# Attention with its channels contracted as 128 plus 64 rows, two groups of tokens at a time

## What was changed

The four weights of attention lie in SBUF as 128 rows of channels 0 to 127, and beside them the remaining 64 rows twice, in partitions 0 to 63 and 64 to 127. The turned inputs have the same form: xT holds 128 rows, and xR the remaining 64, of even groups in partitions 0 to 63 and of odd groups in 64 to 127. Keys, queries, values and the output projection are filled for two groups at once, in both banks: first the 64-row parts of both groups in turns, in two row groups of TensorE, and then the 128-row parts. Fills of positions also come in pairs, one pair of heads after the other. The steps of all fills are given in tables; maxima and turned heads come ahead of the weighting and all others after it. The start uses four banks, two of them those of E, and has no filler matmuls between positions.

```diff
@@ -281,49 +283,67 @@
-    turn_step = lambda quad, g: PER_QUAD * quad + 4 * g + 4 + LAG + 1
+    turn_step = lambda quad, g: PER_QUAD * quad + 4 * g + 4 + LAG + 2
+    EARLY = ("nm", "turn")
+    IMAGES = ((0, 2), (1, 3), (4, 6), (5, 7))
+    V_STEPS = ((1, 5, 11, 15), (47, 49, 55, 56))
+    REL_STEPS = ((), (3, 7, 9, 13), (25, 27, 28, 29), (41, 43, 44, 45), (57, 59, 60, 61), (73, 75, 76, 77))
+    XT_STEPS = (17, 19, 23, 31)
+    Q_STEPS = ((21, 33), (69, 71))
+    K_STEPS = ((35, 37), (36, 39))
+    BACK_STEPS = ((51, 53, 65, 67), (95, 99, 103, 107))
+    OUT_STEPS = ((54, 63, 79, 81), (100, 101, 107, 108))
 
     at_step = {s: [] for s in range(START, STEPS)}
 
     def put(s, kind, c, a, b):
         at_step[s].append((kind, c, a, b))
-    for g in range(DUOS + 1):
-        for kt in range(2 * (g < DUOS)):
-            put(START, "xT", 0, g, kt)
-        for kt in range(2 * (g > 0)):
-            put(START, "k", 0, kt, g - 1)
-    for slab in range(2):
-        for g in range(DUOS):
-            put(START, "q", 0, slab, g)
-    for k in range(2 * len(LINES)):
-        put(START, "rel", 0, k // len(LINES), k % len(LINES))
-    for jj in range(CHUNK):
-        put(2 * jj + 2, "v", 0, jj, 0)
-    for s in range(UNITS):
-        if s % BATCH == 0 and s > 0:
-            put(s, "nm", 0, s // BATCH - 1, 0)
-    put(UNITS, "nm", 0, BATCHES - 1, 0)
-    for k in range(2 * len(LINES)):
-        put(2 * k + 1, "rel", 0, 2 + k // len(LINES), k % len(LINES))
-    for quad in range(2, ALL_QUADS):
-        for k in range(2 * len(LINES)):
-            put(PER_QUAD * (quad - 1) + LAG + k, "rel", quad // QUADS, 2 * (quad % QUADS) + k // len(LINES), k % len(LINES))
-    for c in range(1, NCH):
-        first = (c - 1) * QUADS * PER_QUAD
-        for k in range(2 * DUOS):
-            put(first + 17 + k // 2, "xT", c, k // 2, k % 2)
-            put(first + 27 + k, "k", c, k % 2, k // 2)
-            put(first + 32 + k, "q", c, k // DUOS, k % DUOS)
-        for jj in range(CHUNK):
-            put(first + 2 * PER_QUAD + 2 * jj + 2 + LAG, "v", c, jj, 0)
+    def put_groups(s, kind, c, a, gg):
+
+        for g in range(2):
+            put(s, kind, c, a, 2 * gg + g)
+
+    def put_pairs(s, quad, line):
+
+        for pr in range(2):
+            put(s, "rel", quad // QUADS, 2 * (quad % QUADS) + pr, line)
+
+    for gg in range(DUOS // 2):
+        for g in range(2 * gg, 2 * gg + 2):
+            for kt in range(2):
+                put(START, "xT", 0, g, kt)
+        for half in range(2):
+            put_groups(START, "k", 0, half, gg)
+        put_groups(START, "q", 0, 0, gg)
+    for line in range(len(LINES)):
+        put_pairs(START, 0, line)
+    for gg in range(DUOS // 2):
+        put_groups(START, "q", 0, 1, gg)
+    for m in range(BATCHES):
+        put((m + 1) * BATCH, "nm", 0, m, 0)
     for quad in range(ALL_QUADS):
+        for line, s in enumerate(REL_STEPS[quad]):
+            put_pairs(s, quad, line)
         for g in range(DUOS):
             put(turn_step(quad, g), "turn", quad // QUADS, quad % QUADS, g)
-            if quad % QUADS == QUADS - 1:
-                for h in range(2):
-                    put(turn_step(quad, g) + 1, "back", quad // QUADS, g, h)
-                    put(turn_step(quad, g) + 2 + h, "o", quad // QUADS, 2 * g + h, 0)
+    for g, s in enumerate(XT_STEPS):
+        for kt in range(2):
+            put(s, "xT", 1, g, kt)
+    for half in range(2):
+        for gg in range(DUOS // 2):
+            put_groups(Q_STEPS[half][gg], "q", 1, half, gg)
+            put_groups(K_STEPS[half][gg], "k", 1, half, gg)
+    for c in range(NCH):
+        for g, s in enumerate(BACK_STEPS[c]):
+            for kt in range(2):
+                put(s, "back", c, g, kt)
+        for k, images in enumerate(IMAGES):
+            for jj in images:
+                put(V_STEPS[c][k], "v", c, jj, 0)
+                put(OUT_STEPS[c][k], "o", c, jj, 0)
+    for s in range(START, STEPS):
+        at_step[s].sort(key=lambda f: f[0] not in EARLY)
 
...
+    at_start = len(at_step[START])
+    bank_of = [n % 4 if n < at_start else n % 2 for n in range(len(fills))]
+    before = [max((m for m in range(n) if bank_of[m] == bank_of[n]), default=None) for n in range(len(fills))]
...
-        xT = sb("xT", [KC, 2, CT])
+        xT = sb("xT", [P, CT])
+        xR = sb("xR", [P, CT // 2])
...
-        onT = sb("onT", [KC, 2, DUO])
+        onT = sb("onT", [P, 2, DUO])
+        onR = sb("onR", [P, DUO])
         bank = ps("bank", [P, 2, 512])
-        S = ps("S", [T, 2, 512])
-        E = ps("E", [T, 2, 512])
+        S = ps("S", [P, 2, 512])
+        E = ps("E", [P, 2, 512])
         O = ps("O", [P, 2, 512])
+
+        def bank_at(n):
+
+            return bank[:, bank_of[n]] if bank_of[n] < 2 else E[:, bank_of[n] - 2]
...
             if kind == "xT":
-                eng.activation(xT[:, b, a * DUO:(a + 1) * DUO], src[0:KC, 0:DUO], ACT.Copy).then_inc(done, 1)
+                if b == 0:
+                    eng.activation(xT[:, a * DUO:(a + 1) * DUO], src[:, 0:DUO], ACT.Copy).then_inc(done, 1)
+                else:
+                    r, at = a % 2 * REST, a // 2 * DUO
+                    eng.activation(xR[r:r + REST, at:at + DUO], src[r:r + REST, 0:DUO], ACT.Copy).then_inc(done, 1)
...
-                eng.activation(onT[:, b], src[0:KC, 0:DUO], ACT.Copy).then_inc(done, 1)
+                if b == 0:
+                    eng.activation(onT[:, a % 2], src[:, 0:DUO], ACT.Copy).then_inc(done, 1)
+                else:
+                    r = a % 2 * REST
+                    eng.activation(onR[r:r + REST], src[r:r + REST, 0:DUO], ACT.Copy).then_inc(done, 1)
...
@@ -494,11 +531,15 @@
             for s in range(STEPS):
                 if 0 <= s - LAG < UNITS:
                     exps(s - LAG)
+                for n in numbers[s]:
+                    if fills[n][0] in EARLY:
+                        empty(act, "act", n)
                 w = (s - LAG - 2) // 2
                 if s % 2 == 0 and 0 <= w < UNITS // 2 and w % 2 == 1:
                     heads_out(w)
                 for n in numbers[s]:
-                    empty(act, "act", n)
+                    if fills[n][0] not in EARLY:
+                        empty(act, "act", n)
 
...
             def fill(n):
                 kind, c, a, b = fills[n]
-                if n >= 2:
-                    emptied(pe, n - 2)
-                dst = bank[:, n % 2]
+                if before[n] is not None:
+                    emptied(pe, before[n])
+                dst = bank_at(n)
                 if kind == "xT":
                     pe.wait_ge(s_xn, c * DUOS + a + 1)
+                    part = slice(0, P) if b == 0 else slice(P, C) if a % 2 == 0 else slice(C - P, C)
                     for j in range(4):
-                        ins = pe.transpose(dst[0:KC, j * T:(j + 1) * T], xn[:, 4 * a + j, b * KC:(b + 1) * KC], chip.ident[0:T, 0:T])
-                elif kind == "q":
-                    emptied(pe, number["xT", c, b, 1])
-                    rows = min(P, C - a * P)
-                    for kt in range(2):
-                        ins = pe.matmul(dst[0:rows, 0:DUO], chip.wq[:, kt, a * P:a * P + rows], xT[:, kt, b * DUO:(b + 1) * DUO],
-                                        start=kt == 0, stop=kt == 1)
-                elif kind == "k":
-                    emptied(pe, number["xT", c, b, 1])
-                    for kt in range(2):
-                        ins = pe.matmul(dst[0:KC, 0:DUO], chip.wk[:, kt, a * KC:(a + 1) * KC], xT[:, kt, b * DUO:(b + 1) * DUO],
-                                        start=kt == 0, stop=kt == 1)
-                elif kind == "v":
-                    emptied(pe, number["xT", c, a // 2, 1])
-                    for t in range(2):
-                        for kt in range(2):
-                            ins = pe.matmul(dst[0:T, t * C:(t + 1) * C], xT[:, kt, (2 * a + t) * T:(2 * a + t + 1) * T], chip.wv[:, kt],
-                                            start=kt == 0, stop=kt == 1)
+                        ins = pe.transpose(dst[0:part.stop - part.start, j * T:(j + 1) * T], xn[:, 4 * a + j, part], chip.ident[0:T, 0:T])
...
-                elif kind == "back":
+                else:
                     emptied(pe, number["turn", c, QUADS - 1, a])
+                    part = slice(0, P) if b == 0 else slice(P, C) if a % 2 == 0 else slice(C - P, C)
                     for j in range(4):
-                        ins = pe.transpose(dst[0:KC, j * T:(j + 1) * T],
-                                           on[:, 4 * a + j].rearrange("p h d -> p (h d)")[:, b * KC:(b + 1) * KC], chip.ident[0:T, 0:T])
-                elif kind == "o":
-                    g, h = divmod(a, 2)
-                    emptied(pe, number["back", c, g, 1])
+                        ins = pe.transpose(dst[0:part.stop - part.start, j * T:(j + 1) * T],
+                                           on[:, 4 * a + j].rearrange("p h d -> p (h d)")[:, part], chip.ident[0:T, 0:T])
```

(151 more changed lines are left out.)

## The program it belongs to

```python
qkv = x.reshape(B, HW, C) @ qkv_w + qkv_b            # B 16, HW 196, C 192
q, k, v = split into 12 heads of 16
attn = einsum('bqd,bkd->bqk', q * scale, k)
rel_h = einsum('bhwc,hkc->bhwk', r_q, Rh)            # 14 lines
rel_w = einsum('bhwc,wkc->bhwk', r_q, Rw)            # 14 columns
attn = softmax(attn + rel_h[:, :, :, :, None] + rel_w[:, :, :, None, :])
out = (attn @ v) @ proj_w + proj_b
```

## Where the time went without the edit

| | before |
|---|---|
| median of three runs | 2577.99 us (2574.08 to 2584.17) |
| the profiled execution | 2572.3 us, span 2570.5 us |
| TensorE (PE) busy | 2395.9 us (93%) |
| VectorE (DVE) busy | 1199.7 us (47%) |
| ScalarE (ACT) busy | 967.6 us (38%) |
| granted TensorE clock, mean | 0.978 |
| attention's matmuls into the banks: turned inputs L567 | x192, 248 ns median |
| output projection L604 | x384, 326 ns median |
| positions L617 | x4032, 253 ns median |
| scores L637, turned scores L649 | x2304 each, 347 and 330 ns mean |

### Profiler output for the unedited kernel

One profiled execution on the slowest core, in us unless ns is written; L12 is line 12 of the kernel. 1 busy time (PEld: TensorE's weight loads), 2 busy tenths in 40 slices (PEclk: granted clock), 3 DMA queues, 4 the chain that ended last, 5 costly groups with the idle time before them and its releaser, 6 DMA issues. The chain is left out here.

```text
span 2570.5 us, 60101 instructions
## 1 busy us (share of the span) xinstructions
PE 2395.9 (93%) x22987; PEld 2002.8 (78%) x22988; DVE 1199.7 (47%) x2805; ACT 967.6 (38%) x1610; POOL 488.3 (19%) x557
## 2 busy tenths in 40 slices
PE   6999999999898999999999899999999999899994
PEld 4767776899778996767766899998776766799993
DVE  4655655322553444655555522226465564722224
ACT  2344453343011443344443245440445453133331
POOL 2100000443100111100000433433010101334341
PEclk9999999999997999999999999999999999999997
DMA  5000005111103002000005121114000001511114
GB/s 146 2 8 9 11 7 165 62 40 47 35 0 110 17 12 63 2 9 8 12 5 165 50 77 40 39 36 127 17 9 8 8 9 37 164 37 38 40 40 128
DMA packets 67335, 118.17 MB, mean 46 GB/s; under 512 B 10088, under 2 KB 58430, under 8 KB 65878
## 3 DMA queue, kind: packets, MB, share of 16 engines
q1 hardware_dynamic: 52346, 84.95, 12.0%
q0 software_dynamic: 13920, 28.34, 3.5%
q10 hardware_dynamic: 896, 2.41, 0.3%
HBM read 72.16 MB, written 23.79 MB: 37 GB/s over the span
## 5 line engine op out<-in xcount | busy, mean ns | idle before, releaser
L1146 PE MATMUL pH_f<-xT_f,own_f 96*128 96x128 f32 (+3 forms) x4224 | 502.3, 275 | 2.0 <-DVE xT_f L1227 2.0
L1146 PEld LDWEIGHTS pH_f<-xT_f,own_f 96*128 96x128 f32 (+1 forms) x4224 | 487.2, 191 | 2.9 <-DVE xT_f L1227 2.9
L486 ACT ACTIVATE pt_a<-E_a 98x784 f32<-98x784 f32 x288 | 237.4, 824 | 385.3 <-PE E_a L649 385.3
L1155 PE MATMUL pY_f<-w,hT_f 128*128 (+1 forms) x2112 | 372.8, 326 | 3.0 <-DVE y_f L1238 3.0
L519 DVE TENSOR_REDUCE nm_a<-S_a 98x4 f32<-98x784 f32 x288 | 280.0, 972 | 197.7 <-PE S_a L637 192.4
L1155 PEld LDWEIGHTS pY_f<-w,hT_f 128*128 128x128 f32 (+1 forms) x2112 | 337.6, 185 | 4.2 <-issue 4.2
L1198 ACT ACTIVATE hT_f<-pH_f 128x384 f32<-128x384 f32 (+1 forms) x352 | 168.2, 478 | 455.2 <-PE pH_f L1146 455.2
L637 PE MATMUL S_a<-ka_a,qa_a 64*98 64x196 f32 x2304 | 263.7, 347 | 22.4 <-DVE qa_a L415 12.8
L1238 DVE TENSOR_TENSOR y_f<-pY_f,b 128x192 f32<-128x192 f32 (+1 forms) x176 | 62.9, 357 | 399.8 <-PE pY_f L1155 395.2
L649 PE MATMUL E_a<-qa_a,ka_a 64*98 64x196 f32 x2304 | 243.8, 330 | 2.1 <-ACT pt_a L486 2.1
L637 PEld LDWEIGHTS S_a<-ka_a,qa_a 64*98 64x98 f32 x2304 | 169.1, 161 | 93.5 <-issue 58.6
(11 more groups left out here) (190 smaller groups left out, 2994.7 us busy)
## 6 DMA issues: line engine op xcount, KB each, us to landing
w<-in_L_w_dram SPq DMA_DIRECT2D x6, 4608.0 KB
got_f<-expert_rows_out SPq DMA_DIRECT2D x40, 294.0 KB
ka_a<-onehot SPq DMA_DIRECT2D x6, 1568.0 KB
ka_a<-kT_a SPq DMA_DIRECT2D x72, 98.0 KB, 2.9
expert_rows_in<-xn SPq DMA_DIRECT2D x3, 2352.0 KB
rel<-in_L_rel_dram SPq DMA_DIRECT2D x3, 1792.0 KB
w<-in_L_w_dram SPq DMA_DIRECT2D x2, 1728.0 KB
res<-in_x_dram SPq DMA_DIRECT2D x4, 588.0 KB
```

Source lines behind the costliest of these rows:

```text
L486: act.activation(pt[:, u % 4], E[:, :, 0:DUO], ACT.Exp).then_inc(s_exp, 1)
L1146: ins = pe.matmul(pH[:, k % 2, g, j * rows:(j + 1) * rows], own[0:kk, k % 2, kt, f:f + P], xT[0:kk, k % 2, kt], start=kt == 0, stop=kt == 1)
L1155: ins = pe.matmul(pY[:, 0:C], hT[:, k % 2, j], w2[:, bass.ds(e * (KF * C) + j * C, C)], start=j == 0, stop=j == KF - 1)
```

## Timing with the edit

Change in run time: -2.4%.

| | before | after |
|---|---|---|
| median | 2576.03 us (2568.66 to 2584.17, 4 runs) | 2513.76 us (2509.02 to 2517.12, 4 runs) |
| ratio | | 0.9764, 95% interval 0.9738 to 0.9790 |
| profiled span | 2570.5 us | 2507.2 us |

The account below looks back on a forecast made before the run. The prediction took TensorE's queue to bound attention, as long as VectorE and ScalarE keep up: 55 us from the contraction plus 16 us from the starts make 71, less 5 for new waits, giving 2512 us, range 2478 to 2555.

Parts of the forecast that it names:

- the sum: Whole kernel: 55 us from the contraction and 16 us from the starts, together 71 us, less 5 us for new waits.
- TensorE's queue bounds attention: Three attention stages: TensorE, busy nine tenths or more, sets the pace; work taken from its queue saves its full length.
- The saving: Contraction of 192 channels, all attention stages: each pair of fills falls from 2.64 to 2.07 us; 96 pairs give 55 us.
- The start: Start of each attention stage: 16 us in all from faster positions, besides its pairs' share of the contraction's 55 us.
- the 14 us of the contraction: Starts of the three stages: 8 pairs of fills each, at 0.57 us a pair, part of the contraction's 55 us.
- The other term: Positions at each start: without filler and with four banks, the period falls from 1.94 to VectorE's 1.26 us; 16 us.
- New waits: Attention: two fills in one step put two evacuations ahead of the next row maximum; 5 us taken off the gain.

## Looking back

### Why the time came out as forecast, and where the sum did not

The main cause: two groups' 64-row parts of the contraction run side by side in two row groups of TensorE. With them put in one row group for queries, keys and values (72 of 96 pairs of fills) and everything else left as changed, the kernel took 2572.77 us, 0.9977 of the time before, in place of 0.9764. So with that part taken away 55 us of the 62 are gone, and all else that changed was worth 7 us. In the trace the 64-row part of a pair takes 0.74 us side by side and 1.39 one after the other, 0.65 less.

The Trainium skill, page "TensorEngine Tiling (Array Packing)", section "Theoretical Speedup", gives up to two times for a contraction of at most 64 rows. Here the trace agrees: 1.39 to 0.74 is 1.9 times.

Point by point:

- TensorE's queue bounds attention: held. In the steps of the kernel before TensorE was busy for 296.5 of 306.3 us, and what left its queue in the contraction left the steps: with the side-by-side runs taken away, the steps of a stage became 10.0 to 10.4 us longer, 0.63 to 0.65 for each of the 16 pairs among them.
- The saving was forecast at 0.57 us a pair, from 2.64 to 2.07, 55 us in all. The 64-row part was priced well (0.75 from the scores, 0.74 measured), but the saving differs with the place. In the steps, where a single fill had stood between other instructions and taken 1.38 to 1.48 us, a pair took 2.21, about 0.65 less than two such fills. In the starts, fills had followed one another. The third start before the change, and a pair of its keys after the change:

```profile
1801.86 5.43 PE L577 MATMUL bank_a<-xT_a,wk 96*96 96x392 f32 x16
1807.13 11.00 PE L572 MATMUL bank_a<-xT_a,wq 96*128 96x392 f32 x32
1818.06 0.28 PE L617 MATMUL bank_a<-qT_a,rel 32*32 32x112 f32 x1
...
1749.40 0.91 PE L634 MATMUL bank_a<-xR_a,wk 64*96 64x196 f32 x8 [0.67 <-ACT xR_a L422]
1750.23 1.56 PE L637 MATMUL bank_a<-xT_a,wk 128*96 128x392 f32 x4
1751.72 0.91 PE L634 MATMUL E_a<-xR_a,wk 64*96 64x196 f32 x8
```

  Two pairs of keys had taken 5.27 us and four pairs of queries 10.93, so 2.64 and 2.73 a pair. Now a pair of keys takes 2.32 (0.83 and 1.49) and one of queries 2.28 at full clock. That saves 0.3 and 0.45. The forecast had counted the two parts of a pair at 2.07 without any time at the changes from 64 to 128 rows and back, and 2.21 to 2.32 passed.
- The start was forecast to give 30 us in all, 16 from the filler taken out between the positions and 14 from the contraction's 8 pairs in each of three starts. It gave 9.0 us, and the 14 us of the contraction are the term that failed. The other term came true: over three starts the positions took 26.4 us where they had taken 45.2, 18.8 less. They did become bound by VectorE, as forecast. Its copies of the eight fills at the third stage's start, in the changed kernel's timeline (start, us):

```profile
1769.34 2.55 DVE L448 COPY qa_a<-bank_a 32x448 f32<-32x448 f32 x4 [4.29 <-PE bank_a L677]
1771.93 1.26 DVE L448 COPY qa_a<-E_a 32x448 f32<-32x448 f32 x2
1773.79 1.26 DVE L448 COPY qa_a<-E_a 32x448 f32<-32x448 f32 x2 [0.60 <-PE E_a L677]
1775.09 2.10 DVE L448 COPY qa_a<-bank_a 32x336 f32<-32x336 f32 x4
1777.21 2.08 DVE L448 COPY qa_a<-E_a 32x336 f32<-32x336 f32 x4
```

  They end 9.95 us after they begin, where the same copies had taken 13.9 (1819.10 to 1832.98). But everything else in the starts (inputs, keys and queries) took 89.4 us over three starts, where it had taken 79.5: 9.9 longer and not 14 shorter. The 8 pairs there saved less, as said: 3.0 us a start and not 4.6. And a pair of fills starts only when the inputs of both groups have been emptied, while the positions, now right behind the first half of the queries, wait until these are emptied. TensorE's waits in the third start:

```profile
PE E_a L677 <- issue: 1.8, 1, 1.8
PE bank_a L677 <- ACT qW_a L426: 1.5, 1, 1.5
PE E_a L634 <- ACT xR_a L422: 1.2, 1, 1.2
PE bank_a L634 <- ACT xR_a L422: 0.7, 1, 0.7
```

  The last three and one of 0.4 us make 3.8 us ahead of the positions, where the kernel before had waited 1.2 there. In all TensorE was idle for 6.2 us of this start (38.41 less 32.24 busy) where it had been for 1.4. The second half of the queries now stands behind the positions: its four fills take TensorE the last 7.0 us before the first scores, most of them with nothing for VectorE to empty.
- TensorE's clock is a part of this, but less than half. It was granted 0.78 to 0.83 of full in the changed kernel's starts and 0.97 to 1.00 before. With filler matmuls put back behind each pair of positions it stood at 0.97 to 1.00 again, and inputs, keys and queries took 79.4 us in all, 10.0 less; but the filler made the positions 11.1 longer, and the starts took 116.8 us in all in place of 115.7. So the clock accounts for about 3.3 of the 7 us that a start lacks, and this filler did not win them. Even at that clock inputs, keys and queries took as long as before the change (79.5).
- New waits were forecast at 5 us in all. TensorE's waits for the row maxima grew from 3.2 to 8.1 us in the third stage's steps (to 7.9 in the first), about 15 us in three stages. Its waits for copies of positions ahead of the scores, 4.3 us a stage before, went, and its idle time grew from 9.8 to 13.5 us in a stage's steps, 11 us in all.
- What the forecast did not have: positions of two pairs of heads, which lie in neighbouring groups of 32 rows, overlap. A pair of fills took 0.95 us (three lines) or 1.33 (four), where two single fills had taken 1.42 or 1.80: 0.47 less, 9.4 us of TensorE's queue in a stage's 20 pairs. Kept apart by a wait, they made the steps 4.3 us longer in each stage, 13 us in all, and the kernel 2528.93 us.

So the forecast of 2512 us met 2513.76, but that is partly luck: two misses cancelled. The starts gave 21 us less than forecast, and steps and tails 18 more: 54 us against the first and third stage before (19.0 less 1.0, three times), where 36 were forecast. What made up the 19.0 us can be told from TensorE's busy time in a stage's steps, which fell by 22.7 us (296.5 to 273.8). By the figures above, 20 pairs of the contraction at 0.65 are 13.0 of it and 20 pairs of positions at 0.47 are 9.4; the idle time took back 3.7. The tails, with four pairs of the output projection each, became 1.0 us longer and not shorter: TensorE's idle time there grew from 0.7 to 2.4 us.

The order of the fills matters as a condition. Pairs of positions put into the kernel before, with nothing else changed, made it 45 us slower (2623.61 us), with TensorE waiting 13.1 us for the maxima in the third stage's steps and for banks full of positions. In the new order, with about one pair of fills in a unit, the same pairs went with 8.1 us of that wait.

### What to carry to other kernels

A contraction of 192 is better cut into 128 and 64 than into 96 and 96 if two independent blocks can share the array for their 64-row parts; the duration of any matmul of that form already in the trace prices the 64-row part, but the changes between 64 and 128 rows have to be counted too: here a pair saved 0.65 us among other instructions and 0.3 to 0.45 where fills follow one another. Count a stage's start apart from its steps: there, pairs double what must be emptied before the next fill, and matmuls saved can turn into waits. A part that helps in one order of the fills can cost in another, so try parts and order together.

### What was not expected of the hardware

Fills of positions, each in its own 32 rows, overlapped although they were issued one pair after the other: four lines of two pairs took 1.33 us together, 1.80 as two single fills before the change, and 1.96 when the second waited for the end of the first. At half the granted clock, from 1772.4 us to 1782.6 in the third start, such a matmul took 389 ns in place of 253, and yet the starts with filler matmuls, at 0.97 to 1.00 of full, were no shorter (116.8 us in all for 115.7): what the clock gave to the queries, keys and inputs the filler took from the positions.
